# A recommendation tower on one core: first one-hot ids loaded first on ScalarE's queue, second table in halves, first residues amid the masks, high products two chunks ahead, no filling matmuls

## The chip, the core and the metric

One core of one Trainium2 chip runs the whole program. The time is device microseconds, from a run of the compiled kernel. Before the change three runs took 109.25, 108.56 and 108.70 us, median 108.70 us. Five engines work side by side: TensorE (PE in the rows, with PEld its weight loads), VectorE (DVE), ScalarE (ACT), GpSimd (POOL) and SyncE (SP), which only issues transfers here. ScalarE and GpSimd issue transfers too. Engines wait for each other through semaphores.

## The reference

For 512 samples the reference looks up 26 embeddings of 128 floats, adds the dense vector as 27th, takes all 351 pairwise dot products, appends the dense vector and runs a three-layer network:

```python
e = jnp.stack([tbl_0[ids[:, 0]], ..., tbl_25[ids[:, 25]]], axis=1)      # 512 x 26 x 128
combined = jnp.concatenate([e, r_dense_x[:, None, :]], axis=1)          # 512 x 27 x 128
interact = jnp.einsum('bfd,bgd->bfg', combined, combined)
z = interact[:, _TRIU_I, _TRIU_J]                                       # 512 x 351
h = jnp.concatenate([z, r_dense_x], axis=1)
h = jnp.maximum(h @ W_top1 + b_top1, 0.0)                               # 479 -> 512
h = jnp.maximum(h @ W_top2 + b_top2, 0.0)                               # 512 -> 256
y = h @ W_top3                                                          # 256 -> 1
```

The tables have 1,000, 1,250, 12,500 or 125,000 rows. Everything is float32.

## The kernel before, in words

**Two ways to look up.** Sixteen of the 26 embeddings are gathered: GpSimd issues 64 indirect transfers (L288), each of 128 rows of 128 floats, 8 samples each. Ten small tables are looked up on TensorE instead (`ONEHOT`, L19). Such a table `e` lies in `HC[e]` chunks of 128 rows (8 chunks for seven tables, 10 for three, 86 in all). A mask of 128x512 says which sample picks which row of a chunk, and the product of chunk and mask, summed over the chunks, is the 128x512 of embeddings, already transposed. To keep float32 accuracy with rounded operands, ScalarE writes a rounded copy `high` of the table (L377), VectorE the residue `low` = table - high (L321), and each chunk takes two products, `high` times mask (L449) and `low` times mask (L453). VectorE also makes each mask (L312), from `hot_shifted`, which ScalarE computes from the ids `hot_raw` (L366). High and residue are made in halves of a table; the text calls (e, h) half h of table e. A PE job `hot.i` does chunks 2i and 2i+1, `hot.0` to `hot.42`. A finished table is copied out by ScalarE (L381).

**The rest.** Gathers come in 18 steps: steps 0 to 14 of four gathers, step 15 of two, steps 16 and 17 of one. For step k TensorE transposes the gathered rows (t.k, L464), ScalarE copies them into `emb` (L386), TensorE does the pair products of each sample (i.k, L480 for the first 8 steps, L486 for the others), and VectorE merges them out (L327, L329). The pair products need all ten one-hot tables, so i.0 starts behind `hot.42` and its copy. The samples then go through the network in six blocks (128, 128, 128, 64, 32 and 32): VectorE and ScalarE spread the merged products into `z` (L223), TensorE does layer1.n (L505), layer2.n (L523) and layer3.n (L531), and VectorE and ScalarE apply the activations.

**What sets the order.** On every engine the order is fixed when the program is built: `plan()` schedules jobs greedily with estimated durations and due times (`jobs()`), and PE_ORDER, DVE_ORDER and ACT_ORDER are what comes out. Each engine then runs its list in order and stops at each wait. SyncE's transfers stand in the order of its own block (L248 to L272): the gather ids, then for each one-hot table its ids (`hot_raw`, 256 KB, the same 2 KB row to all partitions) and the table (`tab`, 512 or 640 KB). Three tables fit at a time, so the transfer of table e waits until the residues of table e-3 are made (L257). The weights, `x` and the other dense inputs wait until the last table has landed (L259 to L269); only the small stores and loads follow. ScalarE's own queue carries one transfer, the first half of table 0 (L356).

**Filling matmuls.** TensorE starts with 12 matmuls on zeros (`WARM`, L544), and the planner puts more of them (L540) where it expects a gap: 12 before `hot.0` and 5 before layer1.2.

**VectorE's start.** It writes `blank`, clears the padding of `emb` (L295), prepares the gather ids (L298, L301), converts `chunk_row` (L303, which the ids' shift on ScalarE waits for) and then makes masks: per half table all its masks, then its residue.

## Time and profile before

| what | value |
|---|---|
| runs | 109.25, 108.56, 108.70 us; median 108.70 |
| the profiled execution, its own time | 108.99 us |
| its span, first to last instruction | 107.1 us |
| PE busy | 99.9 us (93%), 1665 matmuls |
| PEld busy | 80.4 us (75%) |
| DVE busy | 72.3 us (68%) |
| ACT busy | 62.7 us (59%) |
| POOL busy | 66.0 us (62%) |
| granted TensorE clock, mean | 1.000 |

The span leaves 1.9 us of the profiled execution's time around it. An engine's share is its busy time over the span. TensorE's shares overstate its work, since matmuls are pipelined and overlap in the record. A float32 product of L464 takes one pass; those of L480, L486, L505, L523 and L531 are recorded as two matmuls each, with a weight load before each.

### The profile page before, as it was taken

How to read it: one execution, taken by the hardware profiler on the slowest of the kernel's cores; microseconds unless marked ns; L12 is line 12 of the kernel's file. 1: busy time of each engine (PE TensorE's matmuls, PEld its weight loads, DVE VectorE, ACT ScalarE, POOL GpSimd, SP SyncE). 2: the span in 40 equal slices, each digit the busy share in tenths (PEclk: the TensorE clock that was granted, in tenths of full speed). 3: DMA queues.
4: the chain of work that ended last, by engine and by line, in shares of the span. 5: the costliest groups of instructions: out<-in, count | busy, mean ns of one | idle time of the engine just before them, and what ended most of it. 6: DMA issues, size and time to landing. Idle time of an engine off the chain costs nothing.

```text
span 107.1 us, 3912 instructions
## 1 busy us (share of the span) xinstructions
PE 99.9 (93%) x1665; PEld 80.4 (75%) x1665; DVE 72.3 (68%) x201; ACT 62.7 (59%) x130; POOL 66.0 (62%) x72
## 2 busy tenths in 40 slices
PE   5999999999999999997979999999999998958991
PEld 2346688888788768875869988998887987937890
DVE  4659999999999999997008999712291057185410
ACT  5067796887969784812250686634278059629623
POOL 3277777777777788777777777777777772000000
PEclk9999999999999999999999999999999999999999
DMA  2799788578789767999322122122212121000000
GB/s 51 224 329 403 210 259 304 141 286 293 171 321 291 188 254 214 151 254 345 100 63 55 51 55 54 51 63 66 55 49 55 49 58 49 6 0 6 6 6 1
DMA packets 6187, 14.96 MB, mean 140 GB/s; under 512 B 1893, under 2 KB 2021, under 8 KB 6027
## 3 DMA queue, kind: packets, MB, share of 16 engines
q1 hardware_dynamic: 3978, 10.25, 29.4%
q0 software_dynamic: 2048, 4.20, 15.9%
q8 instruction: 13, 0.21, 0.8%
q10 hardware_dynamic: 144, 0.26, 0.7%
q14 instruction: 4, 0.03, 0.1%
HBM read 14.70 MB, written 0.00 MB: 137 GB/s over the span
## 4 chain that ended last, share of the span: by engine, by line
PE 46%; POOL 27%; issue 11%; DMA 8%; ACT 4%; DVE 3%; ACTq 0%
POOL gathered L288 27%; PE p L505 16%; DMA gathered<-in_table,row_ids 8%; PE p_z L480 7%; PE p L523 6%; PE p_z L486 6%; PE p_t L464 5%; DVE emb L295 2%; ACT z L223 2%; PE p L453 1%; PE p L449 1%; PE p L531 1%; PE p_z L540 1%; ACT emb L381 1%; PE p_t L523 1%
## 5 line engine op out<-in xcount | busy, mean ns | idle before, releaser
L288 POOL DMA_INDIRECT gathered<-in_table,row_ids x64 | 65.1, 1018 | 22.2 <-issue 18.6
L449 PE MATMUL p<-mask,high 128*128 128x512 f32 x86 | 34.5, 401 | 0.0
L453 PE MATMUL p<-mask,low 128*128 128x512 f32 x86 | 34.2, 397 | 0.1
L312 DVE TENSOR_SCALAR mask<-hot_shifted 128x512 fp32r<-128x512 f32 x86 | 32.2, 435 | 2.2 <-ACT hot_shifted L366 2.2
L453 PEld LDWEIGHTS p<-mask,low 128*128 128x128 f32 x86 | 16.2, 188 | 4.9 <-DVE low L321 1.6
L449 PEld LDWEIGHTS p<-mask,high 128*128 128x128 f32 x86 | 16.2, 188 | 3.0
L505 PE MATMUL p<-z,w_sb 128*64 128x128 f32 (+2 forms) x384 | 17.4, 248 | 1.1 <-issue 0.6
L505 PEld LDWEIGHTS p<-z,w_sb 128*64 128x64 f32 x384 | 16.4, 137 | 2.1 <-issue 1.5
L381 ACT COPY emb<-p 128x512 f32<-128x512 f32 x10 | 11.3, 1126 | 7.6 <-PE p L453 7.6
L377 ACT CAST high<-tab 128x512 fp32r<-128x512 f32 (+1 forms) x20 | 12.1, 651 | 5.1 <-DMA tab<-in_hot_table 5.1
L321 DVE TENSOR_TENSOR low<-tab,high 128x512 fp32r<-128x512 f32 (+1 forms) x20 | 14.4, 718 | 0.0
L337 DVE TENSOR_SCALAR h<-p 64x512 f32<-64x512 f32 (+2 forms) x6 | 3.0, 505 | 14.3 <-PE p L505 14.3
L386 ACT COPY emb<-p_t 128x512 f32<-128x512 f32 (+2 forms) x18 | 9.4, 535 | 4.7 <-PE p_t L464 4.5
L464 PE MATMUL p_t<-identity,gathered 128*128 128x128 f32 x64 | 10.2, 281 | 0.9 <-DMA gathered<-in_table,row_ids 0.9
L223 ACT COPY z<-merged 27x32 f32<-27x32 f32 (+3 forms) x32 | 9.2, 288 | 2.3 <-DVE merged L329 1.9
L464 PEld LDWEIGHTS p_t<-identity,gathered 128*128 128x128 f32 x64 | 7.1, 140 | 3.7 <-DMA gathered<-in_table,row_ids 1.5
L223 ACT COPY z<-merged_pairs 27x128 f32<-27x128 f32 (+1 forms) x16 | 6.3, 394 | 5.5 <-DVE merged_pairs L329 5.3
L366 ACT ACTIVATE hot_shifted<-hot_raw,chunk_row 128x512 f32<-128x512 int32 x10 | 7.2, 721 | 3.6 <-DMA hot_raw<-in_hot_ids 3.6
L480 PE MATMUL p_z<-emb 128*64 128x54 f32 x256 | 7.9, 223 | 0.7 <-ACT emb L381 0.7
L480 PEld LDWEIGHTS p_z<-emb 128*64 128x64 f32 x256 | 7.6, 138 | 1.1 <-ACT emb L381 0.9
L523 PE MATMUL p<-h,w_sb 128*64 128x128 f32 (+2 forms) x160 | 8.2, 255 | 0.0
L394 ACT ACTIVATE h<-p 64x512 f32<-64x512 f32 (+2 forms) x6 | 2.7, 450 | 9.3 <-PE p L505 9.3
(38 smaller groups left out, 72.4 us busy)
## 6 DMA issues: line engine op xcount, KB each, us to landing
tab<-in_hot_table SPq DMA_DIRECT2D x6, 512.0 KB, 4.0
hot_raw<-in_hot_ids SPq DMA_DIRECT2D x10, 256.0 KB, 5.2
tab<-in_hot_table SPq DMA_DIRECT2D x3, 640.0 KB, 4.2
gathered<-in_table,row_ids POOLq DMA_INDIRECT x64, 3.3
w_sb<-in_w SPq DMA_DIRECT2D x1, 1024.0 KB
w_sb<-in_w SPq DMA_DIRECT2D x1, 512.0 KB
tab<-in_hot_table ACTq DMA_DIRECT2D x1, 256.0 KB, 3.0
tab<-in_hot_table SPq DMA_DIRECT2D x1, 256.0 KB, 4.9
```

The lines of the kernel that those rows point to most:

```text
L223: last = copy(dst[:, :, :, s], source[:, :, j * CQ:j * CQ + columns(j)])
L288: nc.gpsimd.indirect_dma_start(gathered[:, g % G_RING, :], None, table, bass.IndirectOffsetOnAxis(row_ids[:, g:g + 1], 0)).then_inc(gather ...
L312: nc.vector.tensor_scalar(mask[:, m % MASK_RING, :], hot_shifted[:, e % TABLE_RING, :], float(-c), None, ALU.is_equal).then_inc(mask_ready, 1)
L321: nc.vector.tensor_tensor(low[:, slot, half(e, h)], tab[:, slot, half(e, h)], high[:, slot, half(e, h)], ALU.subtract).then_inc(low_ready, 1)
L377: nc.scalar.copy(high[:, e % TABLE_RING, half(e, h)], tab[:, e % TABLE_RING, half(e, h)]).then_inc(high_ready, 1)
L381: nc.scalar.copy(emb[:, :, NG + e], p_1[:, e % 2, :]).then_inc(hot_copied, 1)
L449: nc.tensor.matmul(p_1[:, e % 2, :], high[:, slot, c * D:(c + 1) * D], mask[:, m % MASK_RING, :], start=(c == 0), stop=False)
L453: last = nc.tensor.matmul(p_1[:, e % 2, :], low[:, slot, c * D:(c + 1) * D], mask[:, m % MASK_RING, :], start=False, stop=(c == HC[e] - 1))
L464: last = nc.tensor.transpose(p_t[:, k % T_RING, i * P:(i + 1) * P], gathered[:, g % G_RING, :], identity[:])
L480: last = nc.tensor.matmul(p_z[64 * half:64 * half + 64, k % Z_RING, i * w:(i + 1) * w], emb[:, first:first + PAIR, :], emb[:, first:first ...
L505: last = nc.tensor.matmul(l1_columns(n, c, c + 1)[i:i + rows, 0], w1_sb[:, t, c * P + i:c * P + i + rows], z[:, t, BLOCK_AT[n]:BLOCK_AT[n ...
L523: last = nc.tensor.matmul(l2_columns(n, m)[i:i + rows], w2_sb[:, c, m * P + i:m * P + i + rows], h1[:, n % L_RING, c, 0:block_samples(n)], ...
```

## The change

SyncE no longer loads table 0's ids: ScalarE's queue does, ahead of the first half of table 0. SyncE's list is then: gather ids, second half of table 0, ids 1, table 1 in two transfers of 256 KB, ids 2, table 2, and on as before. The second half of table 1's `high` waits for the second transfer alone. VectorE converts `chunk_row` ahead of clearing `emb`. For table 0 it makes two masks, the residue of the first half, two masks, the residue of the second half, then the other four masks. On TensorE the two high products of a `hot` job come first, then its two low products. `WARM` is 9 instead of 12, and the planner puts no filling matmuls. The planner's times and due times are new too, which moves some jobs in the lists. `PAIRED_STEPS` is written as a range, which changes no shape.

```diff
-WARM = 12
+WARM = 9
+TABLES_IN_HALVES = 2
@@ SyncE
             for e in range(NH):
+                if e == 0:
+                    sp.dma_start(tab[:, 0, half(0, 1)], hot_tables[0][:, half(0, 1)]).then_inc(tab_half_in[0], 16)
+                    continue
                 if e >= TABLE_RING:
                     sp.wait_ge(hot_ids_ready, e - TABLE_RING + 1)
                 sp.dma_start(hot_raw[:, e % TABLE_RING, :], hot_ids[:, e, :]).then_inc(hot_ids_in[e], 16)
-                if e == 0:
-                    sp.dma_start(tab[:, 0, half(0, 1)], hot_tables[0][:, half(0, 1)]).then_inc(tab_half_in, 16)
+                if e < TABLES_IN_HALVES:
+                    sp.dma_start(tab[:, e, half(e, 0)], hot_tables[e][:, half(e, 0)]).then_inc(tab_in[e], 16)
+                    sp.dma_start(tab[:, e, half(e, 1)], hot_tables[e][:, half(e, 1)]).then_inc(tab_half_in[e], 16)
                     continue
@@ VectorE
             nc.vector.memset(blank[:], 0.0).then_inc(blank_ready, 1)
+            dve.wait_ge(iota_done, len(SIZES))
+            nc.vector.tensor_copy(chunk_row[:], chunk_row_i[:]).then_inc(chunk_row_ready, 1)
             nc.vector.memset(emb[:, :, SLOTS:PAD], 0.0).then_inc(pad_ready, 1)
...
-            dve.wait_ge(iota_done, len(SIZES))
-            nc.vector.tensor_copy(chunk_row[:], chunk_row_i[:]).then_inc(chunk_row_ready, 1)
...
                 if what == "residue":
-                    make_mask(*i)
-                    make_low(*i)
+                    e, h = i
+                    first, end = h * HC[e] // 2, (h + 1) * HC[e] // 2
+                    ahead = end if e > 0 else 2 if h == 0 else first
+                    make_masks(e, first, ahead)
+                    make_low(e, h)
+                    make_masks(e, ahead, end)
@@ ScalarE
+            act.dma_start(hot_raw[:, 0, :], hot_ids[:, 0, :]).then_inc(hot_ids_in[0], 16)
             act.dma_start(tab[:, 0, half(0, 0)], hot_tables[0][:, half(0, 0)]).then_inc(tab_in[0], 16)
@@ TensorE, one_hot(i)
-                for m in range(i * HOT_PIECE, (i + 1) * HOT_PIECE):
+                chunks = range(i * HOT_PIECE, (i + 1) * HOT_PIECE)
+                for m in chunks:
                     e, c = CHUNKS[m]
...
                     pe.wait_ge(mask_ready, m + 1)
-                    nc.tensor.matmul(p_1[:, e % 2, :], high[:, slot, c * D:(c + 1) * D], mask[:, m % MASK_RING, :],
+                    nc.tensor.matmul(p_1[:, e % 2, :], high[:, e % TABLE_RING, c * D:(c + 1) * D], mask[:, m % MASK_RING, :],
                                      start=(c == 0), stop=False)
+                for m in chunks:
+                    e, c = CHUNKS[m]
                     if c in (0, HC[e] // 2):
                         pe.wait_ge(low_ready, 2 * e + 1 + (c > 0))
-                    last = nc.tensor.matmul(p_1[:, e % 2, :], low[:, slot, c * D:(c + 1) * D], mask[:, m % MASK_RING, :],
-                                            start=False, stop=(c == HC[e] - 1))
-                    last.then_inc(chunk_done, 1)
...
-            def fill(k, n):
...
-                for i in range(n):
-                    nc.tensor.matmul(p_z[:, k % Z_RING, :], blank[:, 0:P], blank[:], start=True, stop=True)
@@ the planner (one row of its new numbers)
-TABLE_AT, TABLE_STEP, IDS_AT, IDS_STEP = 6.0, 3.2, 5.6, 2.5
+TABLE_AT, TABLE_STEP, IDS_AT, IDS_STEP = 4.6, 2.8, 3.95, 2.2
```

TensorE's first instructions, before the change (`p_2` and `p_z` are accumulators that the zero matmuls write, `p_1` that of the one-hot products):

```order
L544 MATMUL p_2<-blank 128x512 [waits blank_ready]
L544 MATMUL p_2<-blank 128x512 x11
L540 MATMUL p_z<-blank 128x512 x12
L449 MATMUL p_1<-mask,high 128x512 [waits mask_ready,high_ready]
L453 MATMUL p_1<-mask,low 128x512 [waits low_ready]
```

and with it:

```order
L558 MATMUL p_2<-blank 128x512 [waits blank_ready]
L558 MATMUL p_2<-blank 128x512 x8
L469 MATMUL p_1<-mask,high 128x512 [waits mask_ready,high_ready]
L469 MATMUL p_1<-mask,high 128x512 [waits mask_ready]
L475 MATMUL p_1<-mask,low 128x512 [waits low_ready]
L475 MATMUL p_1<-mask,low 128x512
L469 MATMUL p_1<-mask,high 128x512 [waits mask_ready] x2
```

Nine zero matmuls stand ahead of the first product instead of 24, and two high products stand ahead of the first that needs a residue.

VectorE's first instructions before:

```order
L294 MEMSET blank 128x256
L295 MEMSET emb 128x512x5
L298 TENSOR_SCALAR ids_clamped<-ids_raw 128x64 [waits ids_in]
L301 TENSOR_SCALAR row_ids<-ids_clamped,ids_raw 128x64 [waits ids_step]
L303 CAST chunk_row<-chunk_row_i 128x20 [waits iota_done]
L312 TENSOR_SCALAR mask<-hot_shifted 128x512 [waits hot_ids_ready]
L312 TENSOR_SCALAR mask<-hot_shifted 128x512 x3
L321 TENSOR_TENSOR low<-tab,high 128x512 [waits high_ready]
```

and with the change:

```order
L308 MEMSET blank 128x256
L310 CAST chunk_row<-chunk_row_i 128x20 [waits iota_done]
L311 MEMSET emb 128x512x5
L314 TENSOR_SCALAR ids_clamped<-ids_raw 128x64 [waits ids_in]
L317 TENSOR_SCALAR row_ids<-ids_clamped,ids_raw 128x64 [waits ids_step]
L327 TENSOR_SCALAR mask<-hot_shifted 128x512 [waits hot_ids_ready]
L327 TENSOR_SCALAR mask<-hot_shifted 128x512
L336 TENSOR_TENSOR low<-tab,high 128x512 [waits high_ready]
L327 TENSOR_SCALAR mask<-hot_shifted 128x512 x2
L336 TENSOR_TENSOR low<-tab,high 128x512 [waits high_ready]
L327 TENSOR_SCALAR mask<-hot_shifted 128x512 x4
```

The conversion moved ahead of the clearing of `emb`, and the first two residues now stand behind two and four masks instead of four and eight.

TensorE late in the program, from layer1.3 on (`p_z` takes pair products, `p_t` transposes), before:

```order
L505 MATMUL p<-z,w_sb 64x64 x31
L486 MATMUL p_z<-emb 32x27 [waits t_copied,second_merged]
L486 MATMUL p_z<-emb 32x27 x31
L486 MATMUL p_z<-emb 32x27 [waits t_copied,second_merged]
L486 MATMUL p_z<-emb 32x27 x15
L464 MATMUL p_t<-identity,gathered 128x128 [waits t_copied,gather_in16]
L464 MATMUL p_t<-identity,gathered 128x128 [waits t_copied,gather_in17]
L531 MATMUL p<-h,w_sb 1x128 [waits h2_ready]
L531 MATMUL p<-h,w_sb 1x128
L523 MATMUL p<-h,w_sb 64x64 [waits h2_ready,y_ready,h1_high_ready,h1_low_ready]
L523 MATMUL p<-h,w_sb 64x64 x15
L486 MATMUL p_z<-emb 32x27 [waits t_copied,second_merged]
```

and with the change:

```order
L485 MATMUL p_t<-identity,gathered 128x128 [waits t_copied,gather_in16]
L485 MATMUL p_t<-identity,gathered 128x128 [waits t_copied,gather_in17]
L552 MATMUL p<-h,w_sb 1x128 [waits h2_ready]
L552 MATMUL p<-h,w_sb 1x128
L507 MATMUL p_z<-emb 32x27 [waits t_copied,second_merged]
L507 MATMUL p_z<-emb 32x27 x7
L544 MATMUL p<-h,w_sb 64x64 [waits h2_ready,y_ready,h1_high_ready,h1_low_ready]
L544 MATMUL p<-h,w_sb 64x64 x15
L507 MATMUL p_z<-emb 32x27 [waits t_copied,second_merged]
```

Only i.16 moved here, ahead of layer2.3. But every instruction in this part now stands 40 places earlier in TensorE's stream after the removal of 20 zero matmuls (a weight load and a matmul each), less before layer1.2, where it is 30; the order of the jobs from layer1.0 to here is otherwise the old one. Elsewhere some t.k stand a few `hot` jobs later than before; t.6 still follows `hot.39` and t.7 follows `hot.42`.

## Rows read from the trace of the kernel before

**Rows 1.** The page, DMA queues: packets, MB, share; and issues: KB, us to landing
```profile
q8 instruction: 13, 0.21, 0.8%
...
gathered<-in_table,row_ids POOLq DMA_INDIRECT x64, 3.3
...
tab<-in_hot_table ACTq DMA_DIRECT2D x1, 256.0 KB, 3.0
```

**Rows 2.** The chain of waits, start, us, what, where the one-hot stage ends
```profile
41.76 8.52 DMA gathered<-in_table,row_ids
...
50.31 0.66 PE p_t L464 x4
50.97 0.23 PE p L449
...
54.82 6.74 PE p_z L480 x224
```

**Rows 3.** The timeline, 0 to 9 us: start, us, engine, instruction [idle before <-releaser]
```profile
0.74 0.39 ACTq L356 DMA_DIRECT2D tab<-in_hot_table  x1
...
1.19 5.10 PE L544 MATMUL p<-blank 128*128 128x512 bf16 x12 [1.19 <-DVE blank L294]
...
4.30 0.17 DVE L303 CAST chunk_row<-chunk_row_i 128x20 f32<-128x20 int32 x1
...
4.67 1.10 POOL L288 DMA_INDIRECT gathered<-in_table,row_ids  x1 [3.02 <-DVE row_ids L301]
...
5.89 0.72 ACT L366 ACTIVATE hot_shifted<-hot_raw,chunk_row 128x512 f32<-128x512 int32 x1 [3.23 <-DMA hot_raw<-in_hot_ids]
...
6.12 2.11 PE L540 MATMUL p_z<-blank 128*128 128x512 bf16 x9
6.52 1.12 ACT L377 CAST high<-tab 128x512 fp32r<-128x512 f32 x2
...
6.65 1.62 DVE L312 TENSOR_SCALAR mask<-hot_shifted 128x512 fp32r<-128x512 f32 x4 [2.18 <-ACT hot_shifted L366]
...
8.95 0.47 PE L453 MATMUL p<-mask,low 128*128 128x512 f32 x1
```

**Rows 4.** DMA issues of 1.0 to 1.5 us, KB, us to landing
```profile
hot_raw<-in_hot_ids SPq DMA_DIRECT2D x1, 256.0 KB, 4.6
```

**Rows 5.** Busy time by engine (instructions) in one stretch: PE, PEld, DVE, ACT, POOL, clock
```profile
20.00:30.00 10.00, 10.00 (x47) 8.03 (x46) 10.00 (x26) 8.19 (x13) 7.87 (x8) 1.00 0.76 247
```

**Rows 6.** The timeline again, four instructions later in the program
```profile
39.52 0.33 SPq L260 DMA_DIRECT2D x_sb<-in_x_t  x1
...
49.35 0.81 DVE L321 TENSOR_TENSOR low<-tab,high 128x640 fp32r<-128x640 f32 x1
...
78.33 3.21 ACT L223 COPY z<-merged 27x128 f32<-27x128 f32 x8 [0.85 <-DVE merged L329]
...
88.05 0.95 POOL L288 DMA_INDIRECT gathered<-in_table,row_ids  x1 [0.30 <-issue]
```

**Rows 7.** The chain of waits, start, us, what, from t.9 to layer1.4
```profile
63.22 0.59 PE p_t L464 x4
...
65.61 3.68 PE p L505 x64
...
80.62 1.08 PE p_z L540 x5
...
89.78 0.81 PE p_t L464 x6
...
90.97 2.09 PE p L505 x64
...
93.94 1.07 issue
...
98.18 2.06 PE p L505 x64
```

**Rows 8.** DMA queues, 92 to 94 us: packets, MB, share
```profile
q8 instruction: 1, 0.02, 3.9%
```

More of the change, by code:

```diff
@@ L39 @@
 PAIR = 2
-PAIRED_STEPS = 8
+PAIRED = range(0, 8)
 HALF = SLOTS // 2
@@ L155, in tower @@
         tab_in = [sem(f"tab_in{e}") for e in range(NH)]
-        tab_half_in = sem("tab_half_in")
+        tab_half_in = [sem(f"tab_half_in{e}") for e in range(TABLES_IN_HALVES)]
         x_in = sem("x_in")
@@ L649, in plan @@
                 continue
-            start = max([at, free[engine]] + [end[n] + (HANDOVER if todo[n][0] != engine else 0) for n in needs[key]])
+            sooner = early(key[1]) if key[0] == "hot" else 0
+            start = max([at, free[engine]] + [end[n] + (HANDOVER if todo[n][0] != engine else 0) -
+                                              (sooner if n[0] == "residue" else 0) for n in needs[key]])
             this = (max(start, free[engine]), -remaining(key), key)
@@ L656, in plan @@
         gap = start - free[engine]
-        if engine == "PE" and gap > fill_least * fill_time + 0.3:
-            if inter < Z_RING or ("merge", inter - Z_RING) in end and end["merge", inter - Z_RING] <= free[engine]:
-                order["PE"].append((free["PE"], ("fill", inter, int((gap - 0.3) / fill_time))))
         if engine == "PE":
```

85 lines of the change are left out of this document (44 added, 41 removed).

## The prediction

> **What bounds the kernel now.** I read the chain of waits first, then the timeline of the places it names, then the busy time by stretch. In the chain [rows 2] the reader is to see that the one-hot stage ends at 54.82 us with i.0, and that what led there was not TensorE's work but a gather: the one issued at 41.76 took 8.52 us to land, where the median gather takes 3.3 [rows 1], and t.6 could start only at 50.31. Behind t.6 stand `hot.40` to `hot.42`, at 0.23 us a product [rows 2]. VectorE is just as late: its last residue runs from 49.35 to 50.16 [rows 6], and `hot.40` needs it. In the stretch from 20 to 30 us both engines are busy for 10.00 of 10 us [rows 5]. So three things end the stage within 0.2 us of each other: VectorE, the late gather, and TensorE right behind them. From 54.82 on the chain is TensorE nearly all the way, with one gap that nothing in the profile explains, 1.07 us from 93.94, in the middle of i.15's equal matmuls [rows 7]. GpSimd issues its last gather at 88.05 [rows 6].
>
> The start is what the change works on [rows 3]: VectorE's first mask stands at 6.65, because ScalarE's shift of the ids began at 5.89, and that one waited for the ids' transfer, which took 4.6 us from its issue [rows 4]. TensorE's first low product runs at 8.95.
>
> **The ids first on ScalarE's queue.** That queue's first transfer is issued at 0.74 [rows 3] and took 3.0 us [rows 1], for the same 256 KB. If the ids take that, they land at 3.74; if they take their own 4.6 us from the new issue, at 5.34. No row shows this transfer in that place. I take the middle, 4.6: the queue position speaks for the short one, the one source row for all partitions for the long one. The shift follows within 0.05 and takes 0.72, so the first mask starts at 5.4 instead of 6.65: **1.25 us earlier**. Bounds: at 3.74 VectorE itself, done with the gather ids at about 4.6 [rows 3], sets 4.6, which is 2.0 earlier; at 5.34 the mask starts at 6.15, 0.5 earlier. The first half of table 0 now lands second on its queue. All four first transfers had landed before `high` (1.12 us for both halves, from 6.52 [rows 3]), so the residues cannot be later than now.
>
> Here the Trainium skill speaks against the change: "DMA: Bandwidth & Descriptors", section Issuing engines are not separate DMA queues, says that transfers started by different engines share the same 16 engines and that a second issuing engine saves only issue time. The rows of before have two 256 KB transfers on the two queues at 3.0 and 4.6 us and so neither prove nor refute it; by the rule the long landing holds, and the sum is rival 1's.
>
> **Two masks, then the residue; two high products ahead.** Mask pairs take half of 1.62 us, 0.81, so the first residue can run at 6.2 to 6.9 and TensorE's first low product at 6.95, 2.0 earlier than 8.95. But VectorE does the same 86 masks and 20 residues in all, and it has no gap to give back [rows 5], so its last residue moves by its start alone: 50.16 to 48.9. The order on TensorE lets it do 0.23 us more ahead of each residue; it waits less behind VectorE, and the whole stage stays tied to VectorE. TensorE's part by itself would be worth up to 2.0.
>
> **The late gather.** The long transfers (`x`, weights) are issued from 39.52 [rows 6], once table 9 has landed, whose transfer waits for residue (6,1). They move with VectorE, 1.25 earlier, and I take the jam in which the gather at 41.76 sits to end as much earlier, since it began when they were issued. The gather itself is issued up to 0.17 later (the conversion of `chunk_row` [rows 3] now stands ahead of the gather ids); it lies inside the jam. So t.6 starts at about 49.05, and i.0 at 53.55: **gain 1.25**. Bounds: 0 (the jam stays), 2.0.
>
> **Table 1 in halves, the chunk row, t.k's new places.** Nothing: table 1 was landed and rounded before its residues were due, and VectorE never stands still [rows 5]. One more issue on SyncE is offset by the one taken away.
>
> **No filling matmuls.** The 12 ahead of `hot.0` ended before its operands were there. The 5 before layer1.2 run from 80.62 for 1.08 us, to 81.70; ScalarE's spreads for layer1.2 end at 78.33 + 3.21 = 81.54 [rows 6, 7]. They fill a wait; without them layer1.2 is at most 0.1 earlier. I take **0.05**.
>
> **Everything from i.0 on, 1.3 earlier.** The gathers don't move with it. t.15 follows t.14 in the six transposes at 89.78 [rows 7]; its last gather is issued at 88.05 - 2 x 1.25 = 85.55 and lands at 88.85, with the 0.17 at 89.0. TensorE would want t.15 at about 88.9: just in time. The last gather lands at 88.05 + 3.3 = 91.35, and t.17 is due after 92. Both still hidden, with 0.1 us left at t.15: a start more than 1.5 us earlier brings less than it is.
>
> **The gap in i.15.** Instructions are fetched in blocks: 13 packets, 0.21 MB [rows 1], 16 KB each. One of them comes between 92 and 94 us [rows 8]. A gap inside equal matmuls without waits is best read as TensorE having used up a block before the next was there; in front of it are 82 very short pairs of weight load and matmul. That place is fixed in the stream. With 40 instructions fewer in front, it falls 20 pairs later: behind i.15, t.16 and t.17, in layer3.2. Then i.15 is not held, its merge, ScalarE's copies and spreads follow at once, and layer1.4 (98.18, that is 7.21 us behind layer1.3 at 90.97 [rows 7]) could come 1.07 us sooner. Some comes back: the gap may reappear, as TensorE then runs through its blocks faster up to the end, and i.8 and i.9, just as short, could get one. I take **0.7**, between 0 and 1.07.
>
> **The sum.** 1.25 + 0.05 + 0.7 = 2.0 us. The profiled execution took 108.99, so 107.0; the median of the runs shown, 108.70, lies 0.3 below it, so **106.7 us**, and a span of 105.1.
>
> **The rivals.** All times are on the footing of the median.
> 1. *The ids still take 4.6 us* wherever they are issued. For it: every partition reads the same 2 KB. Then the start brings 0.5 instead of 1.25: 107.45. Chance 0.2. That is also what the page named above would give.
> 2. *The jam stays where it is*, and t.6 with it. For it: 8.52 us is far from 3.3 [rows 1, 2], and rows do not say which transfer holds the gather. The start brings 0: 108.0. Chance 0.08.
> 3. *The gap stays on the chain* or a new one in i.9 takes its place. 107.4. Chance 0.1.
> 4. *Everything comes*: 2.0 at the start and 1.07 at the gap: 105.6. Against it stands t.15. Chance 0.07.
> 5. *Slower: TensorE works at its low clock when the products come.* The records grant 1.00 throughout, but the pace says otherwise: 12 zero matmuls took 5.10 us, 0.43 each, the level of 1.2 GHz, and the next nine 2.11, 0.23 each, that of 2.4 [rows 3]. Until the rise the engine had been busy without a break since 1.19. Now nine end at 1.19 + 9 x 0.43 = 5.0, then TensorE stands still until about 5.9. If the clock is low then, each product costs 0.43 instead of 0.23. The first eight products or so are free, as TensorE waits for VectorE's third residue; another 0.7 us is free at t.6, where TensorE is early. From some 22 products at the low level on, the 2.0 us gained are gone; with the first 32 low (eight jobs, to about 20 us) 32 x 0.2 - 1.5 = 4.9 are lost, 109 - 2.0 + 4.9 - 0.3 = 111.6. Against it: these products come nearly back to back, as the zero matmuls did when the clock rose. Chance 0.05. The Trainium skill, "TensorE: Matmul & The Clock Gate", section Why this matters for your kernels, asks for continuous work to get the full clock and warns of idle gaps. By that rule the shorter warming and the still stand are a loss; the trace of before agrees as far as the rise followed unbroken work.
>
> The forecast has 0.5. **The range** of 8 in 10 reaches from 105.9 (near rival 4) to 108.1 (rival 2). A change under 1% (107.6 to 109.8) is about what this kernel's runs cannot tell from none. Faster by over 1%: the forecast but for a small part, more than half of rival 1, most of 3, all of 4: 0.74. Within 1%: 0.21. Slower: 0.05.
>
> **What would show it.** The first mask near 5.4; the first low product near 7; the last residue near 48.9; t.6's gather landing near 49; i.0 near 53.5; layer1.2 behind ScalarE's spreads with no work before it; no gap in i.15, but a shorter one within the next 30 matmuls; layer1.4 about 6.5 behind layer1.3. It is wrong if the shift of the ids starts after 5, if t.6 still starts at 50, if products of the first tables are 0.43 apart, or if i.9 stops midway.

## The result, and the profile after

The changed kernel took 108.35 us (median of 12 runs, 107.48 to 109.59) beside 108.88 us of the kernel before (12 runs, 108.52 to 109.37): a ratio of 0.9926, 95% interval 0.9897 to 0.9955. It is faster, by 0.53 us instead of the 2.0 that the sum had. Two more measurements of the same kernel (below) gave 108.29 and 108.30. The profiled execution took 107.74 us, with a span of 105.9; it is one of the shorter ones of its kernel, 0.6 below the median. Ratios here and below leave out the slow executions, over 1.5% above the fastest of their kernel, and medians do not; where most are slow (`weights_late`, `tiny107`) go by the median.

The page of the changed kernel, first the span, then the granted clock in 40 slices:

```profile
span 105.9 us, 3873 instructions
...
PEclk9996799999999999999999999999999999999999
```

The start, from the timeline (start, us, engine, instruction, idle before and its releaser), which answers [rows 3], and the two landings on ScalarE's queue, which answer [rows 1, 4]:

```profile
0.74 0.40 ACTq L375 DMA_DIRECT2D hot_raw<-in_hot_ids  x1
1.16 0.46 ACTq L376 DMA_DIRECT2D tab<-in_hot_table  x1
...
4.88 0.72 ACT L386 ACTIVATE hot_shifted<-hot_raw,chunk_row 128x512 f32<-128x512 int32 x1 [1.73 <-DMA hot_raw<-in_hot_ids]
...
5.63 0.77 DVE L327 TENSOR_SCALAR mask<-hot_shifted 128x512 fp32r<-128x512 f32 x2 [0.92 <-ACT hot_shifted L386]
6.28 1.14 ACT L397 CAST high<-tab 128x512 fp32r<-128x512 f32 x2 [0.67 <-DMA tab<-in_hot_table]
...
6.92 0.69 DVE L336 TENSOR_TENSOR low<-tab,high 128x512 fp32r<-128x512 f32 x1 [0.52 <-ACT high L397]
```
```profile
hot_raw<-in_hot_ids ACTq DMA_DIRECT2D x1, 256.0 KB, 4.1
tab<-in_hot_table ACTq DMA_DIRECT2D x1, 256.0 KB, 5.1
```

The ids come earlier and the first mask stands 1.02 us before its old place. But the first half of table 0, now second on the queue, takes 5.1 us where it took 3.0, and VectorE, with two masks done, waits 0.52 us for the `high` that is made of it.

The end of the one-hot stage: the last residue (timeline), then the chain of waits (start, us, what), which answer [rows 6, 2]:

```profile
48.69 0.81 DVE L336 TENSOR_TENSOR low<-tab,high 128x640 fp32r<-128x640 f32 x1
```
```profile
42.49 7.12 DMA gathered<-in_table,row_ids
...
49.66 0.65 PE p_t L485 x4
...
54.16 2.89 PE p_z L501 x91
```

VectorE ends 0.66 earlier (49.50 for 50.16), the late gather lands 0.66 earlier, and i.0 stands 0.66 earlier. The chain behind it answers [rows 7]:

```profile
64.80 0.19 issue
...
65.32 3.68 PE p L526 x64
...
81.20 3.71 PE p L526 x64
...
90.79 2.09 PE p L526 x64
...
96.72 2.09 PE p L526 x64
```

The stop of 1.07 us in i.15 is gone: layer1.4 follows layer1.3 after 5.93 us instead of 7.21. In its place are small losses: a stop of 0.19 in i.9, and the stretches ahead of layer1.3 and behind layer1.4 are 0.31 and 0.29 us longer. Stretch by stretch, worked out from the chains of the three profiled executions of the changed kernel (`again` and `again2` are told of below), and, in the last column, of `nofill_only`, the kernel before with fewer zero matmuls and no other change:

```
us                       before   after   again   again2   nofill_only
i.0 starts                54.82   54.16   54.06    54.77          54.94
i.0 to layer1.0           10.79   11.16   11.02    10.97          11.00
layer1.0 to layer1.2      16.08   15.88   15.76    15.89          15.85
layer1.2 to layer1.3       9.28    9.59    9.60     9.56           9.59
layer1.3 to layer1.4       7.21    5.93    5.94     5.93           5.93
layer1.4 to the end        8.92    9.21    9.24     9.25           9.23
from i.0 to the end       52.28   51.77   51.56    51.60          51.60
```

Two things stand in it. Everything behind i.0 is 0.51, 0.72 and 0.68 us shorter, stretch by stretch much alike, and as much so with the zero matmuls alone taken away. The start brought 0.66, 0.76 and 0.05: this part changes from execution to execution.

### The profile page after: what moved, and what is told of

It reads as the page before. It is cut to its first block, busy times and chain, and to the rows that moved or that the text cites. A ratio compares the mean times of both kernels' runs of the same rounds, so it can differ in the third digit from the quotient of the medians.

```text
span 105.9 us, 3873 instructions
## 1 busy us (share of the span) xinstructions
PE 96.9 (91%) x1645; PEld 79.6 (75%) x1645; DVE 72.2 (68%) x201; ACT 63.0 (59%) x130; POOL 66.2 (63%) x72
## 4 chain that ended last, share of the span: by engine, by line
PE 45%; POOL 28%; issue 11%; DMA 10%; DVE 3%; ACT 2%
POOL gathered L302 28%; PE p L526 16%; PE p_z L501 7%; DMA gathered<-in_table,row_ids 7%; PE p L544 6%; PE p_z L507 5%; PE p_t L485 5%; DMA ids_raw<-in_gather_ids 3%; DVE z L233 1%; PE p L552 1%; PE p L475 1%; PE p L469 1%; ACT emb L401 1%; PE p_t L544 1%; DVE merged L344 0%
## 5 line engine op out<-in xcount | busy, mean ns | idle before, releaser
L469 PE MATMUL p<-mask,high 128*128 128x512 f32 x86 | 28.2, 410 | 1.7 <-ACT high L397 1.7
L475 PE MATMUL p<-mask,low 128*128 128x512 f32 x86 | 28.1, 407 | 0.1
```

What stands on the lines that cost most here:

```text
L469: nc.tensor.matmul(p_1[:, e % 2, :], high[:, e % TABLE_RING, c * D:(c + 1) * D], mask[:, m % MASK_RING, :], start=(c == 0), stop=False)
L475: nc.tensor.matmul(p_1[:, e % 2, :], low[:, e % TABLE_RING, c * D:(c + 1) * D], mask[:, m % MASK_RING, :], start=False, stop=(c == HC[e] - ...
```

## The experiments

Ratios are to the kernel before on the same chip, with 95% intervals. "Tail" is the time from i.0 to the end of the span.

### The changed kernel again, twice

> The changed kernel as it is, for a second profile and as the base of this call. Three theories for the 1.65 us that the forecast had too much. (C) clock: TensorE falls to its low level after the first products (0.43 us apart from 8.5 to 12 us), and in some runs this lasts long enough to reach the end; then runs spread over more than 1.5 us again, as 107.5 to 109.6 did, and a profile with an undisturbed clock ends earlier than one with 0.984. (F) fetch: gaps of instruction fetch moved from i.15 to i.9 and the last layers; then this profile shows them at the same products as the first one: near the end of i.9, and in layer2.5. (G) gather: t.6 still waits for its late gather, and lands with the dense transfers. Median expected 108.0 to 108.6.

> The changed kernel itself, to have its trace and its time on the same chip as the three beside it: 108.3, i.0 between 54.0 and 54.2, no stall in i.15. Fetch theory: a slower execution than the two profiled before (107.7 and 107.4) shows its extra time as stops of TensorE ahead of the loads 629, 1409 or 1671. Theory that the start sets the difference: i.0 itself comes later.

`again`: 108.29 us (106.94 to 108.45), ratio 0.9918 [0.9886, 0.9951], profiled 107.43. `again2`: 108.30 us (107.25 to 109.71), ratio 0.9921 [0.9884, 0.9958], profiled 108.18. The timeline of `again`, then of `again2`, for the first `high`, the first residue and the last:

```profile
7.00 1.14 ACT L397 CAST high<-tab 128x512 fp32r<-128x512 f32 x2 [1.52 <-DMA tab<-in_hot_table]
7.65 0.69 DVE L336 TENSOR_TENSOR low<-tab,high 128x512 fp32r<-128x512 f32 x1 [1.36 <-ACT high L397]
...
49.60 0.81 DVE L336 TENSOR_TENSOR low<-tab,high 128x640 fp32r<-128x640 f32 x1
```
```profile
6.62 1.14 ACT L397 CAST high<-tab 128x512 fp32r<-128x512 f32 x2 [0.68 <-DMA tab<-in_hot_table]
7.27 0.69 DVE L336 TENSOR_TENSOR low<-tab,high 128x512 fp32r<-128x512 f32 x1 [0.53 <-ACT high L397]
...
49.14 0.81 DVE L336 TENSOR_TENSOR low<-tab,high 128x640 fp32r<-128x640 f32 x1
```

and the chain of `again2` at t.6 and i.0:

```profile
42.94 7.26 DMA gathered<-in_table,row_ids
...
50.24 0.66 PE p_t L485 x4
...
54.77 0.26 PE p_z L501
```

The first mask came at 5.51 and 5.98, the last residue ended at 50.41 and 49.95: VectorE lost up to 1.36 us to table 0's landing, and in `again` it even ended later than in the kernel before. Then two bounds show. In `again` no gather is in the way, and i.0 is 0.76 earlier than in the kernel before although the last residue ended 0.25 later: what it gained there it owes to a gather that came in time. Its chain is TensorE's own work without a stop from the first product to i.0:

```profile
7.67 1.22 PE p L469 x2
...
50.20 0.46 PE p L469 x2
50.65 0.47 PE p L475 x2
```

The second of the last two rows is the low product of `hot.40`, which needs the last residue. The residue ended at 50.41, 0.24 before it: here TensorE holds i.0, with VectorE that little ahead. In `again2` t.6 waits for its gather until 50.24, 0.07 before the old place, and nothing of the start is left. So this slower execution is slower at the start and not at the fixed places in the stream (its one stop there is of 0.20 us): of the two theories named for `again2` the second holds.

### What the fewer instructions do

`nofill_only` is the kernel before with the zero matmuls of the changed one and nothing else: 9 instead of 24 ahead of the first product, none before layer1.2.

> The kernel before with 9 zero matmuls at the start and none later, nothing else. F expects that the stream is 40 instructions shorter, so that i.15 has no gap and layer1.4 comes about 6 us behind layer1.3 instead of 7.2, with a smaller gap before the end: 0.5 to 1.1 us faster. C expects the low clock level at the first products, as TensorE stands still from 5.2 to 8.5 us: products 0.43 apart for 3 us or more, which puts TensorE up to 2 us behind VectorE and i.0 up to 1 us later: same to 1 us slower. Both together: near before.

108.51 us, ratio 0.9964 [0.9932, 0.9995], a little less than the 0.5 to 1.1 us that I expected of it; i.0 at 54.94, tail 51.60 instead of 52.28. The chain behind layer1.3:

```profile
91.38 2.09 PE p L505 x64
93.47 0.99 PE p_z L486 x79
...
97.31 0.51 PE p L505 x11
```

The stop is gone and layer1.4 follows after 5.93 us, as in the changed kernel. This part of the gain is the removal of zero matmuls alone.

Two kernels put instructions back into the changed one. `warm15` has `WARM = 15` for 9. `tiny20` keeps the 9 and adds 20 that cost nothing, while TensorE is idle:

```diff
             for i in range(WARM):
                 nc.tensor.matmul(p_2[:], blank[:, 0:P], blank[:], start=True, stop=True)
+            for i in range(20):
+                nc.tensor.matmul(p_2[:, 0:8], blank[:, 0:P], blank[:, 0:8], start=True, stop=True)
```

> The changed kernel with 15 zero matmuls instead of 9, so that TensorE works until the first product's operands are there (near 6.9 us). C expects products 0.23 us apart from the first on, a granted clock of 1.00, a spread under 1 us and a median 0.3 to 0.7 us below the changed kernel's. F expects no change but for 12 more instructions ahead of every place. If the clock has no part in the end, the median stays within 0.2 us.

> The changed kernel with 20 zero matmuls of 8 columns behind the 9 wide ones, all of them while TensorE has nothing to do. TensorE's stream is then as long in front of i.15 as in the kernel before, and nothing else is changed. Fetch theory (the stall sits at a fixed count of instructions, ahead of weight load 1409, and costs time wherever the work there is short pairs): the stall of about 1.07 us is back in the middle of i.15, layer1.4 follows layer1.3 by about 7.0 instead of 5.9, and the seams that the changed kernel has instead (i.9 at 64.8, layer1.3 0.3 late, layer2.5 0.3 late) are gone; in sum 0.1 to 0.8 us slower than the changed kernel, 108.4 to 109.1. Clock theory (what the zero matmuls changed at the start decides the time): the same as the changed kernel, 108.3, with no stall in i.15.

`warm15`: 109.07 us, ratio 1.0004 [0.9967, 1.0040], i.0 at 54.10, tail 53.09. `tiny20`: 109.51 us, ratio 1.0022 [0.9987, 1.0058], i.0 at 54.26, tail 53.22. Their chains at the same work, `warm15` first:

```profile
92.41 0.99 PE p_z L507 x79
93.40 1.09 issue
94.48 0.42 PE p_t L485 x2
```
```profile
92.75 0.88 PE p_z L507 x65
93.63 1.07 issue
94.70 0.32 PE p_z L507 x14
```

Twenty matmuls that run in 0.7 us of idle time some 90 us earlier bring back the stop at its old place, and six put it between i.15 and t.16, 14 pairs of weight load and matmul later in the program. By their ratios both kernels lose the whole gain. `warm15` has the granted clock at 1.00 all through, and is no faster at i.0 than the first profile of the changed kernel (54.16), so the clock at the start is not what costs there.

The rule becomes plain when TensorE's instructions are counted from the start of the program. The numbers of the table, and what these texts call "load 1409", count its weight loads and its semaphore instructions together: 1665 and 78 in the kernel before. The table has the number behind each stop of over 0.15 us ahead of an instruction that waits for no semaphore, from the traces of twelve of the kernels (a stop's end is taken at the load, which in `warm15` is 0.1 before the matmul of the chain):

```
kernel            counted in all   stops behind i.0: us until number
before                 1743      1.07 1409
start_only             1743      1.07 1409
before_early           1743      0.80 1409
start_t0               1743      1.04 1409,  0.43 1671
tiny20                 1743      1.07 1409,  0.48 1671
warm15                 1729      0.98 1409,  0.69 1671
after                  1723      0.19 629
again                  1723      0.23 629
again2                 1723      0.20 1410
nofill_only            1723      none
ids_sp                 1723      0.64 1671
tiny107                1823      1.12 758,   0.37 1539,  0.33 1799
```

The numbers stay while the work that stands there changes, and they lie 128 to 132 apart (629, 758; 1409, 1539, 1671, 1799). With the matmuls counted too, the numbers 369 (of `weights_late`, below), 629, 758, 1409, 1539, 1671 and 1799 are TensorE's instructions 707, 1219, 1475, 2754, 3011, 3267 and 3523: 512, 256, 1279, 257, 256 and 256 apart, which are multiples of 256 to within one. The traces of the other eight kernels have such stops at 707, 1219 and 3267 alone, or none. Thirteen packets of instructions and 0.21 MB [rows 1] are 16 KB each, and the 3408 instructions of TensorE in the kernel before are 13.3 times 256. The Trainium skill, "Runtime: NRT & Kernel Launch", section Instruction fetch mechanics, gives the block of 16 KB as 256 instructions, and says that the next block is fetched while the current one is executed, the cost mostly hidden. The block is what the count shows. That it is hidden does not hold here: at the short pairs of layer1.3 and i.15, where a block goes by in 2.5 us, TensorE stands still for 1.07 us at the end of it. Why the kernels with 1723 counted run through number 1409 without a stop, or with one of 0.20, the runs do not settle. There it is in layer3.2, and the instruction packet before it is seen at 92.06 (after), 2.2 us ahead of it; in the kernels that stop there, 2.2 (`start_t0`) to 2.7 us lie between the two.

`tiny107` tried another alignment: 2 wide zero matmuls and 107 of 8 columns.

> The changed kernel with 2 wide zero matmuls and 107 of 8 columns ahead of the first product: 100 pairs of load and matmul more in TensorE's stream than in the changed kernel, nothing else. Fetch theory: stops can come only at the fixed counts (loads 629, 1409, 1671 and others 128 or so apart), which now stand 100 pairs earlier in the program: no stop inside i.15, new ones behind it or in layer2.4; the time is other than 108.3, between 107.6 and 109.5, and every stop of over 0.15 us after i.0 stands ahead of a load with the count of one seen before. Theory that the stop belongs to i.15 itself (its work, its wait): it is in i.15 or nowhere.

Its median is 110.07 us, ratio 1.0005 [0.9957, 1.0053]; the profiled execution took 112.57, 2.5 above the median, so only the places of its stops are used, not their sizes. There is none in i.15, and those that are there stand one block behind numbers seen before. The theory that the stop belongs to i.15's own work falls. The kernel was no faster for it.

### What the start is worth

`start_only` is the kernel before with the new start of VectorE, ScalarE and SyncE and TensorE's old order and zero matmuls. `start_t0` also moves one entry of TensorE's order, as the changed kernel has it:

```diff
+PE_ORDER.remove(("transpose", 0))
+PE_ORDER.insert(PE_ORDER.index(("hot", 7)) + 1, ("transpose", 0))
```

> The kernel before with the new start of VectorE, ScalarE and SyncE alone (ids first on ScalarE's queue, table 1 in halves, first residues amid the masks, chunk_row first); TensorE's list, its 12 + 12 + 5 zero matmuls and the order of high and low products are the old ones. G and F: i.0 comes 0.6 to 0.7 us earlier, as with the whole change, the gap of 1.07 us in i.15 stays, i.9 has none; median 0.6 to 0.8 us under before. The forecast's other step (the start brings 1.25) would show 1.2. The clock should be undisturbed, spread under 1 us.

> The kernel before with the new start of VectorE, ScalarE and SyncE, as in the run start_only, and in TensorE's order t.0 alone moved behind hot.7, where the changed kernel has it; products in the old order, all 29 zero matmuls kept. If the loss in start_only was t.0 standing ahead of a gather that came late, TensorE's stop of 3.2 us before 14.8 is gone, i.0 comes at 54.1 to 54.4 instead of 54.8, and the time is 0.4 to 0.8 below the kernel before (108.1 to 108.5), with the stall of 1.07 still in i.15. If the new order of products is needed for the start's gain, i.0 stays at 54.8 and the time at 108.9.

`start_only`: 109.46 us, ratio 1.0024 [0.9986, 1.0062]; its profiled execution, 1.4 us above that median, has TensorE standing 3.27 us ahead of t.0, whose gather, issued at 9.24, took 5.5 us. `start_t0`: 109.54 us, ratio 1.0043 [1.0016, 1.0070]. The stop at t.0 is gone, but i.0 is at 54.74, since t.6 waits for its gather:

```profile
42.45 7.72 DMA gathered<-in_table,row_ids
...
50.21 0.66 PE p_t L473 x4
...
54.74 2.30 PE p_z L489 x71
```

Its tail is 53.48 for 52.28, with a second stop at load 1671. My expectation of 108.1 to 108.5 was wrong twice over: the start brought 0.08 at i.0, and the kernel is slower than the one before, its interval clear of 1.

`old_products` is the changed kernel with the products of a job in the old order, high and low of one chunk and then of the next.

> The changed kernel with the products of each job in the old order, high and low of one chunk, then of the next. By the prediction the order of products is worth nothing, as the stage is tied to VectorE and to t.6's gather: t.6 still starts at 49.6, i.0 at 54.1, time 108.3. The rival (two high products ahead of a residue are what lets TensorE keep up): TensorE falls behind at each table, hot.39 ends later than 49.6 and i.0 comes 0.2 to 0.5 later, 108.5 to 108.8.

108.59 us, ratio 0.9950 [0.9919, 0.9982], i.0 at 54.34 behind a gather that landed at 49.80. By the medians the new order of products is worth 0.3 us; the interval overlaps that of the changed kernel, so a worth other than nothing is not shown.

`ids_sp` takes the first ids back to SyncE's queue, ahead of the second half of table 0.

> The changed kernel with the first ids back on SyncE's queue ahead of the second half of table 0; all else as changed. If the queue is what brought the ids forward, they land at about 6 again, the first mask stands near 6.6, the last residue 0.6 to 1.0 later than 49.50, t.6 and i.0 0.3 to 0.7 later, 108.6 to 109.0. If the landing of table 0's first half sets the start (second on ScalarE's queue in the changed kernel, landed 6.3 to 7.0, and first again here), the half lands at 5, the residue waits for the masks alone, and the last residue is within 0.3 of 49.5: 108.3 to 108.6.

The first mask stood at 6.69, the residue at 7.48 without a wait, the last residue ended at 50.22, and i.0 was at 54.69, its gather landing at 50.14. 108.37 us, ratio 0.9960 [0.9935, 0.9985], beside 108.30 and 0.9921 of `again2` on the same chip. The move of the ids forward by 1 us, the change's main step, is worth 0.07 by the medians and 0.4 by the ratios; the intervals overlap, so it is not shown to be worth anything.

`first_alone` keeps everything behind the first two transfers back:

```diff
+                if e == 1:
+                    sp.wait_ge(tab_in[0], 16)
...
                 sp.dma_start(hot_raw[:, e % TABLE_RING, :], hot_ids[:, e, :]).then_inc(hot_ids_in[e], 16)
```

> The changed kernel with SyncE waiting for the first half of table 0 before it issues the second table's ids and all behind them. If the first transfers share the same engines with those behind them, the first ids land before 4.5 and the half before 5.7, the first mask stands at 5.2 and VectorE doesn't wait for table 0: the last residue ends near 49.0 instead of 49.5 to 50.4; VectorE may wait 0 to 1 us for table 1's ids instead. i.0 comes 0 to 0.5 earlier, 107.9 to 108.4. Rival (each transfer takes its 4 us whatever else is under way): the half lands at 6.3 to 7.0 as in the changed kernel, the second table comes 2 us late, and the time is 108.8 or more.

The ids took 4.0 us and the table's half 4.9, with nothing behind them (the other half of table 0 and the gather ids run beside them on SyncE's queue); the first residue ran at 6.72. So the transfers behind them cost the ids 0.1 us and the half 0.2, no more, of the 4.1 and 5.1 that they take in the changed kernel. The place in the queue counts for the half: first on ScalarE's queue it takes 3.0 in the kernel before and 3.3 in `ids_sp`. 108.96 us, ratio 1.0013 [0.9955, 1.0071]: the second table then came late. My first expectation fell, and the rival held but for the half's landing, 0.2 before its 6.3.

### The gather of t.6

`weights_late` has the transfers of `w1`, `w2`, `w3` and `b2` wait for the last residue:

```diff
+            sp.wait_ge(low_ready, 2 * NH)
             sp.dma_start(w1_sb[:], w1).then_inc(dense_in, 16)
```

> The changed kernel with the weights' transfers on SyncE's queue waiting for the last residue instead of table 9's landing. Jam theory (the weights' long transfers hold up the gather of t.6, which takes 7.1 us instead of 3.3): that gather lands near 46, t.6 doesn't wait, and only the last residue at 49.5 holds the end of the stage; i.0 starts 0.4 to 0.7 us earlier than 54.16, unless the gathers of t.8 to t.10, now under the weights, come late in their place. Rival (the gathers are slow there of themselves): t.6's gather still lands near 49.6 and i.0 stays at 54.1. Time 107.6 to 108.3.

t.6 no longer waits, and i.0 is at 53.18, 3.69 behind the last residue: 1.0 earlier than after. Then the chain says this:

```profile
53.18 3.82 PE p_z L502 x123
57.00 0.80 issue
...
64.83 1.69 issue
```

and the queues of the same kernel from 51 to 54 us (packets, MB, share of the 16 engines):

```profile
q1 hardware_dynamic: 164, 1.08, 87.0%
q0 software_dynamic: 2, 0.00, 0.0%
```

q1 carries the weights, q0 the gathers. While the weights move here, the gathers get 2 packets through in 3 us; in the changed kernel, where no weights move then, they get 68. The Trainium skill, "DMA: Bandwidth & Descriptors", section Issuing engines are not separate DMA queues, says that transfers of all issuing engines run on the same 16 engines; this row agrees. TensorE's two stops, 2.49 us together, stand ahead of loads 369 and 629 (two blocks apart), the first instruction packet of this part having come at 55.50, 2.1 later than in the changed kernel: the instructions are held up too, or come later. Median 110.59 us (108.17 to 111.74), 1.6 above the kernel before on that chip and outside the 107.6 to 108.3 that I expected; the ratio, 0.9952 [0.9897, 1.0006], rests on four of the twelve runs.

Three others try to get the same gain without that price. `weights_spread` issues `w1` in four pieces behind residues 14 to 17 and `w2` behind residue 18; `weights_early` issues the four pieces behind the transfers of tables 6 to 9; `all_early` does so with `w2` too, behind tables 4 and 5. The core of `weights_early`:

```diff
+                if e >= NH - 4:
+                    q = e - (NH - 4)
+                    sp.dma_start(w1_sb[:, q, :], w1[:, q, :]).then_inc(dense_in, 16)
```

> The changed kernel with the 1 MB of layer 1's weights in four pieces, issued behind residues 14 to 17 (one each 2.3 us, the first at about 38.9 with x), and layer 2's weights behind residue 18. Jam theory: 256 KB at a time leave the gathers room; the gather of t.6 lands before 48, and with the last residue at 49.5 i.0 comes 0.5 to 1.0 earlier than in the changed kernel (53.2 to 53.7), as in the run with all weights behind the last residue, but the weights are in before 53 and the instruction packets are not held up, so i.9 has no stop over 0.3: 107.4 to 107.9. Rival (any weights in flight hold the gathers up as long): t.6 at 49.6 as in the changed kernel, 108.3.

> The changed kernel with the 1 MB of layer 1's weights in four pieces, one behind each of the last four tables' transfers (20 to 35 us), instead of all at 41.5. Jam theory: what holds up t.6's gather is gone, t.6 and t.7 run on time, i.0 comes 3.65 us behind the last residue, at 53.2 to 53.8, and no instruction packet is held up later; 107.0 to 107.8. Rival (the gathers or the tables are held up earlier, in the stretch from 22 to 38 us): VectorE or TensorE stops there and the last residue ends after 50.5; 108.5 or more.

> The changed kernel with all weights early: layer 2's in two pieces behind tables 4 and 5, layer 1's in four behind tables 6 to 9, so that after 40 us only x and its rows are on SyncE's queue. If layer 2's half MB kept the jam in weights_early, the gather issued near 42.5 takes under 4 us, t.6 and t.7 run on time, i.0 comes 3.65 to 3.8 behind the last residue (49.5 to 50.0), at 53.2 to 53.8, and the time is 107.0 to 107.9. Rival (the gathers are slow there by themselves, or by x's rows): t.6 at 49.6 to 50.7 again, 108.3.

Which gather ended up on the chain, first in `weights_spread` (twice), then in `weights_early`, then in `all_early`:

```profile
48.71 4.17 DMA gathered<-in_table,row_ids
...
68.88 4.69 DMA gathered<-in_table,row_ids
```
```profile
42.54 8.08 DMA gathered<-in_table,row_ids
```
```profile
32.44 6.09 DMA gathered<-in_table,row_ids
```

`weights_spread`: i.0 at 53.54, 107.91 us (8 runs), ratio 0.9905 [0.9872, 0.9938]; its gain at i.0 is given back by a stop of 0.50 at load 629 in i.9 and at t.10, which waits 0.98 us. `weights_early`: the half MB of `w2` alone, issued at 42.68, keeps t.6's gather as long as before, i.0 at 55.18, 108.38 us, 0.9919 [0.9859, 0.9978]; from 43 to 47 us q1 fills 84.9% of the 16 engines' time with 0.55 MB there, and 89.4% with 0.89 MB in the changed kernel, so the packets take longer when fewer bytes wait, and why is open. `all_early`: t.6 is free, but t.4's gather at 32.44 is now held up, TensorE stands 0.86 us ahead of 38.58 and is still late at i.0, 54.92; 108.47 us, 0.9949 [0.9904, 0.9994]. The jam is moved, not taken away: wherever the 1.5 MB of weights went, some gather came late.

`before_early` is the kernel before with the pieces of `weights_early`; `first_early` and `first_all` are `weights_early` and `all_early` with the wait of `first_alone`.

> The kernel before with the same four early pieces of layer 1's weights. If the jam held the kernel before too, i.0 comes 3.65 behind its last residue at 50.16, at 53.8 to 54.3 instead of 54.82, time 107.9 to 108.4, with the stop of 1.07 in i.15 still there; the difference between this kernel and weights_early is then the change's worth without the jam (0.7 at VectorE and 0.5 to 0.7 in the tail: 1.2 us). If the jam held only the changed kernel, no change: 108.9.

> Both edits in the changed kernel: the second table's ids behind the landing of table 0's first half, and layer 1's weights in four early pieces. If both hold, the last residue ends near 49.0, i.0 comes at 52.7 and the time is 106.5 to 107.3; if only the weights matter, as in weights_early.

> The same, and the second table's ids wait for the landing of table 0's first half. first_alone put the first mask at 5.54 and the residue at 6.72, but VectorE waited again for the second table (VectorE's last residue at 50.06). So nothing at i.0 against all_early, 0 to 0.5 us later: 107.3 to 108.3. The other view, that the first two transfers alone set the start: last residue at 49.0, 0.5 us earlier than all_early.

`before_early`: 110.12 us, ratio 1.0084 [1.0026, 1.0141], with a stop of 1.64 us for the gather issued at 35.77; against my expectation it is slower. `first_early`: 108.06 us, 0.9906 [0.9847, 0.9965]; here no gather is in the way, i.0 is at 53.80, 3.72 behind the last residue at 50.08, and stops of 0.65 and 0.62 at loads 629 and 1671 take the gain back. `first_all`: 108.53 us, 0.9946 [0.9901, 0.9991]; its profiled execution, at 110.47, lies 1.9 above its median. No version beats the changed kernel by more than their intervals; `weights_spread` and `first_early`, with medians 0.2 to 0.4 lower, come nearest.

## Why the prediction was wrong

The sum had three terms, 1.25 + 0.05 + 0.7, against the profiled execution, and took off 0.3 for the median.

**The start: 1.25 forecast, 0.66, 0.76 and 0.05 measured.** Two steps failed.
- The step that failed first is "its last residue moves by its start alone: 50.16 to 48.9", with no wait for `high` between masks and residue. It rests on "All four first transfers had landed before `high`, so the residues cannot be later than now", which reads the old landings for a new order. The residues were indeed not later (the first at 6.92 for 8.19, behind two masks instead of four), but the half of table 0 that had been first on its queue (3.0 us) is second now and lands at 6.3 to 7.0, and VectorE, with two masks done, stands still until `high` is made. The mask is 0.67 to 1.14 earlier, and VectorE, without a gap to give back, carries the wait of 0.52 to 1.36 to its end: last residue 0.66 earlier, 0.25 later, 0.21 earlier. The size for the ids was nearly right: 4.0 to 4.5 us from their issue, between the two bounds (3.0 and 4.6); rival 1 had half of the truth, and the wrong half of the start had been looked at.
- "They move with VectorE, 1.25 earlier" held as to its direction and failed as a size. t.6 starts 8.1 to 8.2 us behind the issue of `w1` in the kernel before (50.31 - 42.13), in the changed one (49.66 - 41.53) and in `again2` (50.24 - 42.08). But that issue moved only 0.60 and 0.05 earlier, as it hangs on VectorE through table 9. Nor is the distance fixed: it is 7.7 in `old_products`, 6.3 in `tiny20`, and in `again` t.6 started 6.85 behind the issue and waited for no gather. Rival 2, the jam that stays, is what `again2` shows. `weights_late` shows that the weights are what holds the gather, which the rows of before could not say. The gather itself was issued at 42.49 for 41.76, 0.73 later and not the 0.17 of the prediction; it lay inside the jam all the same.

**The filling matmuls: 0.05 forecast.** From layer1.0 to layer1.2 the changed kernel takes 0.19 to 0.32 us less, and `nofill_only` 0.23 less. A miss of about 0.2 in a small term.

**The gap in i.15: 0.7 forecast, 0.3 to 0.5 measured.** The mechanism was the one read from the rows, and so was the cut for what comes back, but the cut was too small: 1.28 us are gained at its place, and 0.8 to 1.0 are given back in the other stretches (ahead of layer1.0, where i.9 is, ahead of layer1.3 and behind layer1.4). The two terms together, 0.75 forecast, came out at 0.51, 0.72 and 0.68, and at 0.68 with the zero matmuls alone removed; that they fit is in part luck, one being too small by about as much as the other was too large. The shorter stop within the next 30 matmuls came only in `again2`, with 0.20 us.

**The time for the median.** The profiled execution of before lay near its median (108.99 to 108.88), those of the changed kernel below theirs (107.74, 107.43 and 108.18, to 108.3). Spans that are 1.17, 1.48 and 0.73 us shorter stand beside a gain of 0.55 between medians. With three profiles this can be chance, or there are executions that no profile has caught; it stays open.

**The rivals.** Rival 5 happened as a fact: with the shorter warming the granted clock is low in two slices of the page and twelve products take 4 us between 8.5 and 12.5, where `warm15` has fifteen. The busy time by stretch, the changed kernel and then `warm15` (PE, PEld, DVE, ACT, POOL, clock, DMA share, GB/s):

```profile
8.50:12.50 4.00, 4.00 (x12) 3.05 (x12) 4.00 (x11) 2.84 (x5) 3.09 (x4) 0.57 0.98 329
```
```profile
8.50:12.50 4.00, 3.58 (x15) 2.33 (x14) 4.00 (x11) 3.17 (x6) 3.08 (x4) 1.00 1.00 348
```

In this profile it cost nothing, because VectorE is busy for 4.00 of 4 us in both and made the same 11 tiles; i.0 is at 54.16 and 54.10. In `again` it can have cost a little: twelve products 0.43 apart from 7.67 on put TensorE behind, it has no stop up to i.0, and at the last residue it is 0.24 behind VectorE, which is the most that was lost. About a dozen products were low, not the 22 from which it would have decided. Rival 3 held in part (the stop in i.9). For rival 4, t.15 was as near as the prediction had it: in `old_products`, with i.0 only 0.48 earlier, TensorE waits 0.29 us for its gather, since GpSimd issues its last gather at 88.88 there and at 88.63 in the changed kernel, 0.6 later than the 88.05 of before and not 0.17. The measured 108.35 is outside the range of 105.9 to 108.1: rival 2 was priced with the whole 0.7 of the gap, and no case had a start that brings little together with a median above the profiled execution.

**What the change's parts are worth**, as far as the runs tell: the shorter stream 0.4 us in the kernel before (`nofill_only`) and 0.8 to 1.2 in the changed one (`warm15` and `tiny20` against it, by the medians); the new start between nothing and 0.5 with the shorter stream, its interval overlapping that of `nofill_only`, and a loss of 0.2 to 0.5 by the ratios without it (`start_only`, `start_t0`, `tiny20`), which only in `start_t0` is clear of nothing. The two do not simply add: in three of the four kernels with the new start and a count of 1729 or 1743 (`start_t0`, `tiny20`, `warm15`) a second stop of 0.4 to 0.7 stands at load 1671, which the kernel before does not have. Why is open.

## What to carry to other kernels

Before an earlier first operand is booked as a gain, follow every operand that the next two instructions need, with the landing it will have in its new place in the queue and not with the one it had: here VectorE had its first mask 1.0 us earlier and then stood 0.5 us ahead of the first residue. When three engines end a stage within a microsecond of each other, the worth of speeding one is the distance to the next, and that distance changes from execution to execution by as much as the gain. In a long stream of short matmuls, count the instructions: a stop ahead of an instruction that waits for nothing, and that keeps its count when the work is moved, is best read as the fetch, and removing or adding a handful of instructions anywhere ahead decides which work it hits.

## What was not expected of the hardware

- Twenty matmuls of 8 columns in idle time at 5 us cost 1.2 us at the end of the kernel (`tiny20`, 109.51 to 108.3; 1.1 by the ratios).
- The stops of the fetch stand multiples of 256 instructions apart, to within one, in every kernel, whatever work is there, and are as long as 1.69 us in `weights_late`.
- Two packets of gathers in 3 us beside 164 of one long weight transfer: the gathers hardly move at all; a half MB is enough for a gather of 8.08 us in place of 3.3.
- 256 KB of ids, where every partition reads the same row, take 4.0 us even when only two other transfers of that size are under way (`first_alone`), 4.6 and 3.0 being what the ids and the first table half took in the kernel before [rows 1, 4].
